# Counting graph edges in narrower destination ranges, with slots loaded by two queues

## The chip, the cores and the metric

The kernel runs on one core of one Trainium2 chip. The metric is the device time of one execution in microseconds (us). The core's engines work side by side and wait for each other by semaphores: TensorE (PE in the rows; PEld is its weight load), VectorE (DVE), ScalarE (ACT), GpSimd (POOL) and SyncE (SP), which here only issues DMAs. A row's name with a q behind it (SPq, POOLq) is the engine's instruction queue, its sequencer.

## The reference

A graph attention network of three parallel layers of four heads (192 columns each) over N = 1250 nodes with 768 features, and 41,250 + 1,250 edges:

```
x1 = relu(x @ W_ah + b_ah)
for each layer:  h = x1 @ W;  e = leaky_relu(as[src] + ad[dst])
                 alpha = softmax of e over the edges of each dst
                 out[dst] = sum over edges of alpha * h[src], plus b, then relu
y   = relu(concat(three outs) @ W_out + b_out)
out = layernorm(x + y)
```

src and dst come sorted by dst. The kernel doesn't walk the edges for each head. It counts once how often each pair (src, dst) occurs, into a dense table of 1250 x 1250, and every head is then a dense masked softmax and a product over all pairs, weighted with the counts. The change concerns how that table is made, and the last output tile.

## The kernel before, in words

**Counting.** dst nodes are cut into 50 windows of WD = 25 consecutive nodes. Since edges are sorted by dst, the edges of a window are a consecutive run. VectorE finds for every window where its run starts: it takes the highest and lowest dst of 10 groups of 33 edges on each of 125 partitions (L758, L759), compares them with every window's bounds (L763 to L766), reduces (L767), and TensorE and VectorE bring the starts into a `table` in one row (L775). For each window SP then reads the start into a register (`value_load`), and issues a DMA of a slot of 1024 edges, 8 on each of 128 partitions (L339; windows 5 to 7 are loaded by ScalarE's queue, L572). A slot is longer than the run; edges outside the window match nothing. The longest run of a window, to whole groups, has 957 edges here.

The slots come in seven batches of 2 to 10 windows, each with one semaphore. When a batch has landed, VectorE makes key columns from all its edges (`key_columns`, seven small operations, L804 to L812): a key for src within its block of 125 and one for the place of (dst, block of src) in a window's 250 columns, which need two key columns, since a one-hot has 125 places. Then one instruction per window (`one_hots`, L817) writes one-hot vectors in f16, 12 blocks of 125 x 2, into one of two buffers. TensorE multiplies them (`edge_products`, L1071): 8 products of 125 x 250 sum the counts in PSUM, and an identity product (L1082) adds the self edges. Two windows share a PSUM bank; ScalarE copies it to the table `cntT` as 16-bit integers (L538) and writes a mask of empty pairs into a ring `stage` (L542), which TensorE turns by blocks of 125 dst (`mask_block`, L1090), ScalarE evacuating the result (L548, L551).

**Beside it.** TensorE's instruction order is written out by hand. Between windows stand steps of x1 = x W_ah (L1106, two instructions each, evacuated at L559, L560), 108 in all: 12 ahead of the first window, three for every four windows, and the rest behind the last. The order is fixed: a step behind a window waits when the window waits. VectorE, when its last one-hots are made, reduces the weights to score vectors (L790, 136 times, fed by SP's loads of W at L328 that stand behind the slots on SP). The scores (L1143) need both x1 and the score vectors. Then come the products h = x1 W in six parts (L1162), beside which VectorE takes the maximum of masked scores (L904, 100 times), then the pairs of heads (L1240), and the output product (L1311).

**The extra turn.** Should a run be longer than its slot, a loop (`more_counts`) goes over all windows again. It is written without a branch: where nothing is left it makes one turn for window 0 which adds zeros. It stands after the first tile of h: SP loads a slot, VectorE makes keys and one-hots, TensorE multiplies, VectorE adds the counts (L867) and makes the mask (L869), TensorE turns it, ScalarE writes it. TensorE does most products of the next h tile within the turn.

**The end.** The output has 10 tiles of 125 rows. For each, TensorE makes 108 products of 384 columns (18 blocks of features, two halves, three products of split numbers), VectorE adds the bias (L1042), takes the maximum with 0 and adds x (L1047), takes statistics of two halves (L1051), and normalises (L1058); SP stores.

POOL's queue makes constants at the start, and stores the heads' outputs (L499) in the pair loop. In the functions that follow are the lines that the change touches.

## Time and profile before

| | us |
|---|---|
| median of three runs | 990.22 |
| lowest, highest of the runs | 989.37, 992.16 |
| the profiled execution | 991.79 |
| its span (first to last instruction) | 990.0 |
| TensorE busy | 959.0 |
| VectorE busy | 760.2 |
| ScalarE busy | 365.5 |
| GpSimd busy | 22.0 |

The rows further down come from the profiled execution. Its time is 1.8 us more than its span, the part in front of and behind the instructions, and 1.57 above the median. Times in rows count from the span's start. Busy times are unions of what an engine's instructions cover; a matmul's end is modelled, and consecutive matmuls overlap, so the distance from start to start is the better measure of what one costs. A number in brackets with an arrow is idle time in front of the instruction and what ended it.

### The profile page before, as it was taken

The page shows a single profiled execution, that of the slowest core. Times are in us where ns is not written, and L with a number is a line of the kernel's source. Part 1 is how long each engine was busy: PE and PEld are TensorE (multiplying, and loading weights), DVE is VectorE, ACT ScalarE, POOL GpSimd, SP SyncE. Part 2 cuts the span into 40 slices and gives each one's busy share as a digit, 9 for nine tenths or more (in the row PEclk, how much of TensorE's full clock was granted, in tenths as well). Part 3 has the DMA queues.
Part 4 walks back from the last instruction along what each step waited for, and adds up shares of the span by engine and source line. Part 5 has one row for each costly group of instructions (what it writes and reads, how often), then busy time and mean ns, then how long its engine had stood idle before and what let it go on. Part 6 is the DMA issues. An engine that isn't in the chain of part 4 may idle for free. (4 is left out here: it accounts for less than half of the span.)

```text
span 990.0 us, 14405 instructions
## 1 busy us (share of the span) xinstructions
PE 959.0 (97%) x5560; PEld 889.9 (90%) x5560; DVE 760.2 (77%) x1062; ACT 365.5 (37%) x524; POOL 22.0 (2%) x34
## 2 busy tenths in 40 slices
PE   6899999999999999999999999999999999999996
PEld 3667764999999999999999999999999869999996
DVE  5999998799999749997998998988878183233232
ACT  1344433112222234555555465465464461001000
POOL 1000000000000000001001000010010000000000
PEclk9999999999999999999999999999999999999999
DMA  5123172254344381216317135138632163223211
GB/s 184 23 55 144 34 249 72 99 162 156 96 159 130 112 234 63 81 50 130 91 39 167 53 89 118 52 90 287 192 92 72 46 185 127 104 80 109 76 32 32
DMA packets 54361, 108.10 MB, mean 109 GB/s; under 512 B 10684, under 2 KB 37917, under 8 KB 53158
## 3 DMA queue, kind: packets, MB, share of 16 engines
q1 hardware_dynamic: 36740, 66.34, 21.9%
q0 software_dynamic: 4048, 18.60, 7.5%
q10 hardware_dynamic: 13522, 22.47, 7.0%
q8 instruction: 34, 0.56, 0.2%
q14 instruction: 17, 0.14, 0.0%
HBM read 80.31 MB, written 27.08 MB: 108 GB/s over the span
## 5 line engine op out<-in xcount | busy, mean ns | idle before, releaser
L1240 PE MATMUL ps<-R_W 125*125 125x193 f32 x2400 | 397.8, 327 | 5.0 <-ACT R_XIN L679 3.9
L1240 PEld LDWEIGHTS ps<-R_W 125*125 125x125 f32 x2400 | 391.3, 188 | 8.7 <-ACT R_XIN L679 7.6
L664 ACT ACTIVATE R_W<-R_EXP,s 125x1250 f32<-125x1250 f32 x120 | 161.2, 1344 | 162.8 <-PE ps L1240 98.3
L945 DVE SCALAR_TENSOR_TENSOR R_W<-R_W,R_CNT 125x1250 f32<-125x1250 f32 x120 | 174.5, 1454 | 3.9 <-DVE R_EXP L934 2.0
L904 DVE CUSTOM_DVE_ANT_0 R_ROWS<-R_MASK,R_ROWS 125x1250 bf16<-125x1250 bf16 x100 | 138.5, 1452 | 3.7 <-ACTq L617 3.7
L1162 PE MATMUL ps<-Wl_hi,x_hi 128*125 128x384 f32 x360 | 122.4, 340 | 0.0
L1162 PE MATMUL ps<-Wl_hi,x_lo 128*125 128x384 f32 x360 | 122.0, 339 | 0.0
L1162 PE MATMUL ps<-Wl_lo,x_hi 128*125 128x384 f32 x360 | 121.9, 339 | 0.0
L1311 PE MATMUL ps<-Wo_hi,xs_hi 128*125 128x384 f32 x324 | 109.5, 338 | 0.3 <-PE ps L1289 0.3
L1311 PE MATMUL ps<-Wo_lo,xs_hi 128*125 128x384 f32 x324 | 109.2, 337 | 0.0
L1311 PE MATMUL ps<-Wo_hi,xs_lo 128*125 128x384 f32 x324 | 109.2, 337 | 0.0
L934 DVE SCALAR_TENSOR_TENSOR R_EXP<-R_EXP,s 125x1250 f32<-125x1250 f32 x60 | 90.8, 1515 | 21.1 <-DMA R_EXP<-u_dram 14.1
L934 DVE SCALAR_TENSOR_TENSOR R_EXP<-R_X,s 125x1250 f32<-125x1250 f32 x60 | 90.6, 1510 | 18.4 <-ACT R_W L664 18.0
L1042 DVE TENSOR_TENSOR R_EXP<-ps,R_EXP 125x768 f32<-125x768 f32 x10 | 9.6, 957 | 100.9 <-PE ps L1311 100.9
L817 DVE TENSOR_TENSOR R_EXP<-R_EXP 128x3000 f16<-128x3000 f16 x50 | 83.3, 1717 | 3.7 <-PE ps L1082 2.6
L637 ACT COPY R_HOUT<-ps 125x384 f32<-125x384 f32 x60 | 28.9, 481 | 142.4 <-PE ps L1162 142.0
L1106 PE MATMUL ps<-R_W 128*128 128x500 f32 (+1 forms) x180 | 74.0, 544 | 6.8 <-DMA R_W<-in_xT 6.8
L1071 PEld LDWEIGHTS ps<-R_EXP 128*125 128x125 f16 x400 | 46.0, 139 | 25.2 <-issue 13.1
L1162 PEld LDWEIGHTS ps<-Wl_hi,x_hi 128*125 128x125 f32 x360 | 67.2, 187 | 0.5 <-issue 0.4
L1162 PEld LDWEIGHTS ps<-Wl_lo,x_hi 128*125 128x125 f32 x360 | 67.0, 186 | 0.0
L1162 PEld LDWEIGHTS ps<-Wl_hi,x_lo 128*125 128x125 f32 x360 | 67.0, 186 | 0.0
L1071 PE MATMUL ps<-R_EXP 128*125 128x250 f16 x400 | 54.9, 280 | 7.8 <-DVE R_EXP L817 7.6
(143 smaller groups left out, 799.4 us busy)
## 6 DMA issues: line engine op xcount, KB each, us to landing
xs_dram<-R_XIN POOLq DMA_DIRECT2D x18, 625.0 KB, 9.3
h_dram<-R_HOUT ACTq DMA_DIRECT2D x30, 336.0 KB
R_W<-h_dram SPq DMA_DIRECT2D x12, 840.0 KB
R_ROWS<-as_dram SPq DMA_DIRECT2D x12, 625.0 KB, 4.4
R_EXP<-u_dram SPq DMA_DIRECT2D x6, 1250.0 KB, 6.4
R_X<-u_dram SPq DMA_DIRECT2D x6, 1250.0 KB, 5.6
R_ROWS<-in_W_all SPq DMA_DIRECT2D x18, 384.0 KB, 3.2
Wo_sb<-in_W_out POOLq DMA_DIRECT2D x1, 6912.0 KB, 27.9
```

Source lines behind the costliest of these rows:

```text
L637: nc.scalar.copy(h_out[:, slot, t % 2 * HALF:(t % 2 + 1) * HALF], bank((2 * c + t) % 4)[0:PT, 0:HALF]).then_inc(S["h_sb"], 1)
L664: nc.scalar.activation(prob[r % PSLOTS], expo[:, r % XSLOTS], ACT.Exp, bias=s02[:, r % NT, ds(2 * p + r // NT, 1)]).then_inc(S["exp_done"], 1)
L817: return nc.vector.tensor_tensor(slot.rearrange("p (b q c) -> p b q c", b=blocks, c=EPR), cols.unsqueeze(1).broadcast_to((KP, blocks, PT * ...
L904: nc.vector.tensor_tensor_reduce(out=masked[:, i % 2], in0=mask[:, b], in1=asB[0:PT, hh % 2], scale=1.0, scalar=NOBODY, op0=ALU.add, op1=A ...
L934: nc.vector.scalar_tensor_tensor(out=expo[:, r % XSLOTS], in0=uB[q][0:PT, 0], scalar=s08[:, r % NT, ds(2 * p + q, 1)], in1=uB[q][0:PT, 1], ...
L945: nc.vector.scalar_tensor_tensor(out=prob[r % PSLOTS], in0=prob[r % PSLOTS], scalar=HUGE, in1=cntT[:, r % NT], op0=ALU.min, op1=ALU.mult). ...
L1042: ins = nc.vector.tensor_tensor(yt[:, i].rearrange("p (c f) -> p c f", c=2), y_ps, boB.rearrange("p (c f) -> p c f", c=2), ALU.add)
L1071: ins = mm(acc, o[:, h, 2, :, c], o[:, h, 0:2, :, c].rearrange("p g q -> p (g q)"), start=(first and h == 0 and c == 0), stop=(last and h ...
L1106: ins = mm(bank(5 + i % 3)[:, 0:w], W_ah_sb[m][:, k], xT[g][:, k], start=(k == 0), stop=(k == KT - 1))
L1162: ins = mm(place, xx[:, k, t * PT:(t + 1) * PT], ww[n][:, k], start=(k == 0 and i == 0), stop=(k == blocks[-1] and i == 2), skip_group_che ...
L1240: ins = mm(ps[0:PT, o:o + HW], prob[r % PSLOTS][:, t * PT:(t + 1) * PT], hB[:, q, j], start=(j == 0 and t % 2 == 0), stop=(j == NT - 1), s ...
L1311: ins = mm(ps[0:PT, o:o + HALF], xx[i][:, k], ww[:, k, half], start=(k == 0 and n == 0), stop=(k == OK - 1 and n == 2))
```

## The change

The dst nodes are cut into 105 ranges of 12 (the last of 2) instead of 50 of 25, and a slot has 512 edges, 4 on each partition. A range has 120 columns, so one key column for dst is enough, and a key batch has six operations. One VectorE instruction makes the one-hots of two ranges (a unit, 8 blocks of 125 x 2), and TensorE makes 4 products of 120 columns for each range, with one or two identity products; four ranges share a PSUM bank. There are nine batches instead of seven. The first half of each batch is loaded by SP, the second by POOL, each with its own semaphore, and VectorE waits for both; ScalarE loads none. The starts are found with 16-bit numbers, whose window bounds are copied out beforehand, and the final reduction becomes four pairwise maxima. POOL writes the block numbers of the extra turn with twenty small instructions instead of one.

The extra turn takes 2048 edges with 16 chunks, and may touch two blocks of dst, so it makes two masks; TensorE's products of the next two h tiles are spread over its waits. On these edges the longest run to whole groups has 495, so it is again one turn that adds zeros.

The last output tile is made in two parts, of 512 and of 256 columns, one after the other, and VectorE treats the first while TensorE makes the second.

```diff
-WD = 25
-NW = N // WD
+WD = 12
+NW = -(-N // WD)
+NP = NW * WD
 MC = NT * WD
-CPW = 8
+UNITS = [(w, min(w + 2, NW)) for w in range(0, NW, 2)]
+NU = len(UNITS)
+BANKS = [(w, min(w + 4, NW)) for w in range(0, NW, 4)]
+NG = len(BANKS)
+CPW = 4
...
+MORE_CPW = 16
+MORE = KP * MORE_CPW
...
+BLOCKS = CPW // EPR * 2
+BATCHES = [(0, 4), (4, 8), (8, 16), (16, 28), (28, 40), (40, 54), (54, 70), (70, 88), (88, NW)]
...
+LAST = ((0, BANK), (BANK, D))
...
+        def load_slot(eng, w, signal):
+
+            start = eng.value_load(table[0:1, ds(w, 1)], min_val=0, max_val=EDGES)
+            eng.dma_start(e8[:, ds(w, 1)].rearrange("p o i s -> p (o i s)"),
+                          edges[ds(start, SLOT)].rearrange("(p i) s -> p (i s)", i=CPW)).then_inc(signal, 16)
 
...
             for i, (w0, w1) in enumerate(BATCHES):
-                with sp.Fori(w0, min(w1, ACT_SLOTS[0]) if i == 1 else w1) as w:
-                    start = sp.value_load(table[0:1, ds(w, 1)], min_val=0, max_val=EDGES)
-                    sp.dma_start(e8[:, ds(w, 1)].rearrange("p o i s -> p (o i s)"),
-                                 edges[ds(start, SLOT)].rearrange("(p i) s -> p (i s)", i=CPW)).then_inc(win_in[i], 16)
+                with sp.Fori(w0, (w0 + w1) // 2) as w:
+                    load_slot(sp, w, win_in[i])
...
-            nc.gpsimd.iota(block_no[:].rearrange("o (b i) -> o b i", b=NT), pattern=[[1, NT], [0, NW // NT]], base=0,
-                           channel_multiplier=0).then_inc(S["consts_made"], 1)
-
+            for second in range(2):
+                for b in range(NT):
+                    in_b = [w for w in range(NW) if in_block(w * WD + second * (WD - 1)) == b]
+                    ins = nc.gpsimd.iota(block_no[0:1, second * NW + in_b[0]:second * NW + in_b[-1] + 1],
+                                         pattern=[[0, len(in_b)]], base=b, channel_multiplier=0)
+            ins.then_inc(S["consts_made"], 1)
+
+            pool.wait_ge(S["table_sb"], 1)
+            for i, (w0, w1) in enumerate(BATCHES):
+                with pool.Fori((w0 + w1) // 2, w1) as w:
+                    load_slot(pool, w, win_in_pool[i])
...
-            with act.Fori(*ACT_SLOTS) as w:
-                start = act.value_load(table[0:1, ds(w, 1)], min_val=0, max_val=EDGES)
-                act.dma_start(e8[:, ds(w, 1)].rearrange("p o i s -> p (o i s)"),
-                              edges[ds(start, SLOT)].rearrange("(p i) s -> p (i s)", i=CPW)).then_inc(win_in[1], 16)
...
+            nc.vector.tensor_copy(win_lo_g, over_g(win_lo))
+            link(nc.vector.tensor_copy(win_hi_g, over_g(win_hi)))
...
+            nc.vector.tensor_tensor(reaches[:, 0], over_w(highest), win_lo_g, ALU.is_ge)
+            link(nc.vector.tensor_tensor(reaches[:, 1], win_hi_g, over_w(lowest), ALU.is_ge))
             nc.vector.tensor_tensor(reaches[:, 0], reaches[:, 0], over_w(to_end), ALU.mult)
             link(nc.vector.tensor_tensor(reaches[:, 1], reaches[:, 1], over_w(group_end), ALU.mult))
-            nc.vector.tensor_reduce(reach.rearrange("p s w -> p (s w)"), reaches.rearrange("p s w g -> p (s w) g"),
-                                    axis=AX.X, op=ALU.max).then_inc(S["reach_sb"], 1)
+            rows = lambda v: v.rearrange("p s w g -> p (s w) g")
+            link(nc.vector.tensor_tensor(rows(reach4), rows(reaches)[:, :, 0:4], rows(reaches)[:, :, 4:8], ALU.max))
+            link(nc.vector.tensor_tensor(rows(reach2), rows(reach4)[:, :, 0:2], rows(reach4)[:, :, 2:4], ALU.max))
+            link(nc.vector.tensor_tensor(rows(reach_g), rows(reach2), rows(reaches)[:, :, 8:GP], ALU.max))
+            nc.vector.tensor_tensor(reach.rearrange("p s w -> p (s w)"), rows(reach_g)[:, :, 0], rows(reach_g)[:, :, 1],
+                                    ALU.max).then_inc(S["reach_sb"], 1)
...
-                nc.vector.scalar_tensor_tensor(out=k3[:, :, :, 2], in0=j, scalar=-float(PT), in1=halves(s),
+                nc.vector.scalar_tensor_tensor(out=k2[:, :, :, 1], in0=j, scalar=-float(PT), in1=s,
                                                op0=ALU.mult, op1=ALU.add)
-                link(nc.vector.scalar_tensor_tensor(out=t, in0=halves(d), scalar=float(NT), in1=j, op0=ALU.mult, op1=ALU.add))
-                at = first.unsqueeze(2).broadcast_to((KP, count, CPW)).rearrange("p w (h c) -> p w h c", c=EPR)
-                link(nc.vector.tensor_tensor(k3[:, :, :, 0], t, at, ALU.subtract))
-                link(nc.vector.tensor_scalar(k3[:, :, :, 1], k3[:, :, :, 0], -float(PT), None, ALU.add))
...
+            def one_hots(key, slot, blocks):
...
-                dve.wait_ge(win_in[i], 16 * (w1 - w0))
-                key_columns(e8[:, w0:w1], keys[:, w0:w1], win_at[:, w0:w1], w1 - w0, key_room, link)
-                for w in range(w0, w1):
-                    if w >= ONES:
-                        dve.wait_ge(S["win_done"], w - ONES + 1)
-                    one_hots(keys[:, w], ones[:, w % ONES]).then_inc(S["ones_ready"], 1)
+                dve.wait_ge(win_in[i], 16 * ((w0 + w1) // 2 - w0))
+                dve.wait_ge(win_in_pool[i], 16 * (w1 - (w0 + w1) // 2))
+                key_columns(e8[:, w0:w1], keys[:, w0:w1], win_at[:, w0:w1], w1 - w0, CPW, key_room, link)
+                for un in range(w0 // 2, -(-w1 // 2)):
+                    wa, wz = UNITS[un]
+                    if un >= ONES:
+                        dve.wait_ge(S["win_done"], un - ONES + 1)
+                    one_hots(keys[:, wa:wz].rearrange("p w k -> p (w k)"), ones[:, un % ONES, 0:(wz - wa) * BLOCKS * PT * EPR],
+                             (wz - wa) * BLOCKS).then_inc(S["ones_ready"], 1)
...
-                        one_hots(keys[:, 0], ones_more).then_inc(S["more_ones"], 1)
...
-                        nc.vector.tensor_scalar(stage_more, cntT[:, :, ds(block_of(dve, w) * PT, PT)], 0.0, None,
-                                                ALU.is_equal).then_inc(S["more_stage"], 1)
+                        for second in range(2):
+                            dve.wait_ge(S["more_mm"], 2 * nth + second + 1)
+                            nc.vector.tensor_scalar(stage_more, cntT[:, :, ds(block_of(dve, w, second) * PT, PT)], 0.0, None,
+                                                    ALU.is_equal).then_inc(S["more_stage"], 1)
 
...
+                y_ps = ps[0:PT, (1 - i) * 2 * BANK:(2 - i) * 2 * BANK]
+                if t < NT - 1:
+                    parts = [((0, D), halves(y_ps)[:, :, 0:HALF], halves(yt[:, i]), halves(boB))]
+                else:
+                    parts = [((f0, f1), y_ps[:, f0:f1], yt[:, i, f0:f1], boB[:, f0:f1]) for f0, f1 in LAST]
+                for n_part, ((f0, f1), y_part, yt_part, bo_part) in enumerate(parts):
+                    dve.wait_ge(S["y_ps"], t + 1 + n_part)
+                    nc.vector.tensor_tensor(yt_part, y_part, bo_part, ALU.add).then_inc(S["y_sum"], 1)
+                    dve.wait_ge(S["y_sum"], t + 1 + n_part)
+                    nc.vector.scalar_tensor_tensor(out=yt[:, i, f0:f1], in0=yt[:, i, f0:f1], scalar=0.0,
+                                                   in1=xres[:, i, f0:f1], op0=ALU.max, op1=ALU.add).then_inc(S["res_used"], 1)
+                    dve.wait_ge(S["res_used"], t + 1 + n_part)
+                    if t == NT - 1:
+                        ins = nc.vector.bn_stats(stats[:, n_part], yt[:, i, n_part * HALF:(n_part + 1) * HALF])
+                if t < NT - 1:
+                    for c in range(2):
+                        ins = nc.vector.bn_stats(stats[:, c], yt[:, i, c * HALF:(c + 1) * HALF])
...
-                        ins = mm(acc, o[:, h, 2, :, c], o[:, h, 0:2, :, c].rearrange("p g q -> p (g q)"),
-                                 start=(first and h == 0 and c == 0), stop=(last and h == CPW // EPR - 1 and c == EPR - 1), skip_group_check=True)
+                        ins = mm(acc, o[:, h, 1, :, c], o[:, h, 0, 0:MC, c], start=(first and h == 0 and c == 0),
+                                 stop=(last and h == chunks // EPR - 1 and c == EPR - 1), skip_group_check=True)
...
+            def unit(u):
+
+                if u % 2 == 0 and u >= 4:
+                    pe.wait_ge(S["acc_free"], u // 2 - 1)
+                    pe.wait_ge(S["stage_sb"], u // 2 - 1)
+                pe.wait_ge(S["ones_ready"], u + 1)
+                for i, w in enumerate(range(*UNITS[u])):
+                    each = BLOCKS * PT * EPR
+                    edge_products(acc_cols(w), ones[:, u % ONES, i * each:(i + 1) * each], CPW, w % 4 == 0, False)
+                    own = acc_cols(w).rearrange("p (x j) -> p x j", j=NT)
+                    d0, d1 = w * WD, min(w * WD + WD, N)
+                    cuts = sorted({d0, d1} | {d for d in range(PT, N, PT) if d0 < d < d1})
+                    for a, z in zip(cuts, cuts[1:]):
+                        ins = mm(own[:, a - d0:z - d0, a // PT], ident16[0:PT, 0:PT], ident16[0:PT, a % PT:a % PT + z - a],
+                                 start=False, stop=(z == d1), skip_group_check=True)
+                ins.then_inc(S["win_done"], 1)
...
                     with pe.Fori(0, each) as w:
                         nth = t * NW + w
+                        h_products(0, 1, range(KT // 2))
                         pe.wait_ge(S["more_ones"], nth + 1)
-                        edge_products(bank(7)[0:PT, 256:256 + MC], ones_more, True, True).then_inc(S["more_ps"], 1)
-                        h_products(0, 1, range(KT - 1))
-                        pe.wait_ge(S["more_stage"], nth + 1)
-                        pe.wait_ge(S["more_mask"], 2 * nth + 1)
+                        edge_products(bank(7)[0:PT, 256:256 + MC], ones_more, MORE_CPW, True, True).then_inc(S["more_ps"], 1)
+                        h_products(0, 1, range(KT // 2, KT - 1))
+                        pe.wait_ge(S["more_stage"], 2 * nth + 1)
+                        pe.wait_ge(S["more_mask"], 4 * nth + 1)
+                        mask_block(stage_more, 4, S["more_mm"])
+                        h_products(0, 2, range(KT - 2))
+                        pe.wait_ge(S["more_stage"], 2 * nth + 2)
+                        pe.wait_ge(S["more_mask"], 4 * nth + 3)
                         mask_block(stage_more, 4, S["more_mm"])
...
+                    o = (1 - i) * 2 * BANK
+                    for f0, f1 in LAST:
+                        for k in range(OK):
+                            ins = y_products(t, k, ps[0:PT, o + f0:o + f1], slice(f0, f1))
+                        ins.then_inc(S["y_ps"], 1)
```

## Rows read from the trace of the kernel before

**Rows 1.** The page, busy time and share of the span by engine.

```profile
PE 959.0 (97%) x5560; PEld 889.9 (90%) x5560; DVE 760.2 (77%) x1062; ACT 365.5 (37%) x524; POOL 22.0 (2%) x34
```

**Rows 2.** The timeline where counting ends (start, us, instruction).

```profile
115.85 0.35 DVE L790 CUSTOM_DVE_ANT_0 R_EXP<-R_ROWS 128x192 bf16<-128x192 f32 x1
...
116.98 3.60 PE L1106 MATMUL ps<-R_W 128*128 128x500 f32 x8
...
155.18 2.55 DVE L875 TENSOR_TENSOR Wl_lo<-R_W,Wl_hi 128x2304 fp32r<-128x2304 f32 x1
155.61 12.79 PE L1143 MATMUL ps<-R_X,u_place 128*24 128x500 f32 x36
```

**Rows 3.** The timeline, VectorE's key columns and one-hots within counting.

```profile
63.30 0.23 DVE L804 CAST R_EXP<-R_EXP 128x160 f32<-128x160 int32 x1
...
64.98 11.72 DVE L817 TENSOR_TENSOR R_EXP<-R_EXP 128x3000 f16<-128x3000 f16 x7
...
107.70 8.24 DVE L817 TENSOR_TENSOR R_EXP<-R_EXP 128x3000 f16<-128x3000 f16 x5
```

**Rows 4.** The timeline, TensorE's windows, a step of x W_ah and a mask block.

```profile
61.47 1.08 PE L1106 MATMUL ps<-R_W 128*128 128x500 f32 x2
...
62.39 1.07 PE L1071 MATMUL ps<-R_EXP 128*125 128x250 f16 x8
...
63.44 1.12 PE L1071 MATMUL ps<-R_EXP 128*125 128x250 f16 x8
...
114.22 0.75 PE L1090 MATMUL ps<-ident,R_ROWS 125*125 125x125 f16 x10
...
114.80 1.07 PE L1071 MATMUL ps<-R_EXP 128*125 128x250 f16 x8
```

**Rows 5.** SP's loop over slots: timeline, then durations, starts and landing by line.

```profile
13.65 70.50 SPq L339 DMA_DIRECT2D R_EXP<-in_edges  x47
...
L339 SPq MOVE R_EXP<-in_edges x47: 29/29/29, 13.6 to 83.7; - x47
...
L337 SPq ALU_OP  x47: 32/37/48, 14.1 to 84.2; - x47
...
DMA to landing us min/median/max: 1.5/1.7/5.4
```

**Rows 6.** A DMA of POOL and its sequencer's operations around it; a value load of ScalarE.

```profile
454.27 0.96 POOL L499 DMA_DIRECT2D xs_dram<-R_XIN  x1 [3.15 <-ACT R_XIN L690]
...
L499 POOLq MOVE xs_dram<-R_XIN x1: 29/29/29, 453.7 to 453.7; - x1
...
L498 POOLq ALU_OP  x1: 32/32/32, 454.3 to 454.3; - x1
...
15.83 1.28 ACT L559 ACT_TABLE_LOAD   x1 [15.71 <-PE ps L1106]
...
L571 ACTq TENSOR_LOAD <-table x1: 487/487/487, 16.4 to 16.4; - x1
```

**Rows 7.** The timeline, the reduction that ends the search for starts.

```profile
9.52 1.20 DVE L767 TENSOR_REDUCE R_CNT<-R_CNT 125x100 f32<-125x1000 f32 x1
```

**Rows 8.** TensorE's waits for one-hots: timeline; busy time and granted clock (PEclk) after.

```profile
26.68 1.37 PE L1071 MATMUL ps<-R_EXP 128*125 128x250 f16 x8 [2.37 <-DVE R_EXP L817]
...
28.00:32.00 4.00, 4.00 (x15) 2.46 (x14) 2.54 (x3) 0.66 (x2) 0.00 (x0) 0.65 0.08 6
...
174.04 1.87 PE L1071 MATMUL ps<-R_W 128*125 128x250 f16 x8 [1.10 <-DVE R_W L817]
```

**Rows 9.** The timeline, the last tile's chain, a short sum, and ten transposes.

```profile
982.39 0.96 DVE L1042 TENSOR_TENSOR R_EXP<-ps,R_EXP 125x768 f32<-125x768 f32 x1 [14.43 <-PE ps L1311]
...
984.38 1.02 DVE L1051 BATCH_NORM_STATS2 stats<-R_EXP 125x6 f32<-125x384 f32 x2
...
176.06 0.42 DVE L867 TENSOR_TENSOR R_CNT<-ps,R_CNT 125x250 f32 x1 [2.07 <-PE ps L1071]
...
787.58 1.29 PE L1254 MATMUL ps<-ident,R_XIN 125*128 125x125 f32 x10
```

More of the change, by code:

```diff
@@ L166, in gnn_program @@
             W_ah_sb.append(v)
-        key_t, o = view(R_W, o, KP, (CPW * max(z - a for a, z in BATCHES),))
+        key_t, o = view(R_W, o, KP, (CPW * WIDEST,))
         stage, o = view(R_ROWS, 0, PT, (NT, RING), f16)
@@ L174, in gnn_program @@
         W_ah_sb.append(v)
-        key_j, o = view(R_ROWS, o, KP, (CPW * max(z - a for a, z in BATCHES),))
-        ones, o = view(R_EXP, 0, KP, (ONES, BLOCKS * PT * EPR), f16)
+        key_j, o = view(R_ROWS, o, KP, (CPW * WIDEST,))
+        ones, o = view(R_EXP, 0, KP, (ONES, 2 * BLOCKS * PT * EPR), f16)
+        o = KT * HALF
         e8, o = view(R_EXP, o, KP, (NW, CPW, 2), i32)
@@ L279, in gnn_program @@
         win_in = [sem(f"win_in{i}") for i in range(len(BATCHES))]
+        win_in_pool = [sem(f"win_in_pool{i}") for i in range(len(BATCHES))]
         asB_in = [sem("asB_in0"), sem("asB_in1")]
@@ L793, in reduce_v, with key_columns @@
                                                        ).then_inc(S["v_made"], 1)
-            def key_columns(raw, out, first, count, room, link):
-                wide = count * CPW
+            def key_columns(raw, out, first, count, chunks, room, link):
+                wide = count * chunks
                 e8f = room[0][:, 0:2 * wide].rearrange("p (w s i) -> p w s i", w=count, s=2)
-                d, s = e8f[:, :, 0], e8f[:, :, 1]
+                halves = lambda v: v.rearrange("p w (h c) -> p w h c", c=EPR)
+                d, s = halves(e8f[:, :, 0]), halves(e8f[:, :, 1])
@@ L811, in key_columns @@
-                link(nc.vector.tensor_tensor(k3[:, :, :, 0], t, at, ALU.subtract))
-                link(nc.vector.tensor_scalar(k3[:, :, :, 1], k3[:, :, :, 0], -float(PT), None, ALU.add))
-            def one_hots(key, slot):
-                blocks = BLOCKS
+                link(nc.vector.scalar_tensor_tensor(out=t, in0=d, scalar=float(NT), in1=j, op0=ALU.mult, op1=ALU.add))
+                at = halves(first.unsqueeze(2).broadcast_to((KP, count, chunks)))
+                link(nc.vector.tensor_tensor(k2[:, :, :, 0], t, at, ALU.subtract))
@@ L1064, in _, with edge_products @@
             pe.wait_ge(S["consts_made"], 4)
[L1066 to L1069 removed]
+            def edge_products(acc, ones, chunks, first, last):
+                o = ones.rearrange("p (h g q c) -> p h g q c", g=2, q=PT, c=EPR)
+                for h in range(chunks // EPR):
                     for c in range(EPR):
[L1071 to L1073 removed]
@@ L1293, in _, with y_products @@
             pe.sem_inc(S["y_ps"], 1)
+            def y_products(t, k, place, half):
+                i = t % 2
+                for n, (xx, ww) in enumerate(((xs_hi, Wo_hi), (xs_hi, Wo_lo), (xs_lo, Wo_hi))):
+                    ins = mm(place, xx[i][:, k], ww[:, k, half],
+                             start=(k == 0 and n == 0), stop=(k == OK - 1 and n == 2))
+                return ins
             for t in range(1, NT):
```

228 lines of the change are left out of this document (110 added, 118 removed).

## The prediction

> **What bounds the kernel now.** I read the page first: TensorE is busy for 97% of the span [rows 1]. So a change pays only where it shortens TensorE's own list or a wait in front of it, and what is won early reaches the end if nothing later waits on a clock of its own. Then I read the order of time around the counting stage. VectorE makes its last one-hots and turns to the score vectors (L790) at 115.85; TensorE leaves the last window at 116.98 [rows 2]. VectorE then needs until 155.18 for the score vectors, 39.3 us, and TensorE needs until 155.61 for the remaining steps of x W_ah, 38.6 us [rows 2]. The scores (L1143) need both, so the two lists end together: a gain in counting reaches the scores only by the slower of the two.
>
> Inside counting, VectorE's one-hots follow each other without a gap, 8.24 us for five, so (8.24 - 1.7) / 4 = 1.63 us from start to start; a batch of key columns costs 64.98 - 63.30 = 1.68 [rows 3]. A window costs TensorE 63.44 - 62.39 = 1.05, a step of x W_ah 62.39 - 61.47 = 0.92, and a mask block 114.80 - 114.22 = 0.58 [rows 4]. Over 50 windows VectorE has 50 x 1.63 + 7 x 1.6 = 93, TensorE 50 x 1.05 + 37 x 0.9 + 9 x 0.6 = 91: both are full. SP, which feeds them, is not: its 47 loads of slots start at 13.65 and are all out by 84.15 [rows 5], long before the last window.
>
> **One-hots and products.** An instruction now writes 2,000 elements a partition for two windows, where it wrote 3,000 for one. If all of the 1.63 scales it takes 1.09; if as much of it is fixed as one of the seven small operations of a key batch takes, 1.68 / 7 = 0.24, it takes 1.17. I take 1.12. 53 units and nine batches of six operations (1.68 x 6 / 7 = 1.4 for the wide ones, 1.35 on average): 59.4 + 12.2 = 71.6 us, 21 less than now. TensorE: eight products of 120 columns for eight of 250, and two or three small identity products for one. The nearest row is the mask block: ten f16 products of 125 columns with their weight loads in 0.58, so 0.058 each; I take 8 x 0.058 + 2.2 x 0.1 = 0.68 a unit (bounds: 0.58, if every one goes at 0.058, and 1.05 x 10 / 9 = 1.17, if the count of instructions sets it; it is nearest to the mask block, of the same type and almost the same width). With 39 steps of x W_ah (0.92, the six narrow ones 0.5) and nine mask blocks: 36 + 33.4 + 5.5 = 75 us. ScalarE evacuates 27 banks of 480 columns for 25 of 500: no change.
>
> **Loading by two queues.** This is the step on which all hangs. 105 slots instead of 50 are loaded, 52 by SP and 53 by POOL, whose queue was empty here. SP's interval is (70.50 - 0.35) / 46 = 1.525 us [rows 5]; a value load, register work, the DMA and a branch, waiting for nothing. For POOL the trace has no such loop. Its sequencer goes on from the MOVE before a DMA to the next operation in about 0.55 us (453.7 to 454.3, the DMA starting at 454.27), SP's in about 0.5 (13.6 to 14.1) [rows 5, 6]. The next operation runs while the DMA's 0.96 us on the engine have just begun, so the 0.96 lies beside the next turn of the loop. A value load too runs beside its engine's work: ScalarE's began at 16.4 under a table load of 15.83 to 17.11 [rows 6]. So POOL's interval p = 1.525 + 0.05 = 1.575. Lower end 1.49 (SP's own steady pace, estimated from the first part of the same row, and no extra), upper end 1.575 + 0.95 = 2.5 (all of the DMA's engine time in series); I take the value from the row of the queue's own sequencer. Landing: 1.7 for SP [rows 5], and 0.95 more for POOL, so 2.6. Behind the slots on SP stand the loads of W for the score vectors; they now start at about 94 instead of 84, still before VectorE comes to them. Behind them on POOL stands nothing before the middle of the h products. ScalarE loses three loads that nothing waited for.
>
> The table that both queues wait for comes later: four pairwise maxima over 1,890 elements replace the reduction of 1.20 [rows 7]; at 0.54 ns an element plus 0.2 each 1.8 us, so +0.6 (bounds 0 and 1.2). The four comparisons have twice the elements at half the bytes, and I take them as equal. The copies of the window bounds lie before the edges land, and POOL's nineteen more constants before the table; without that cover they would cost a few us at the start. The first slot starts at 14.3 instead of 13.65.
>
> The last batch has nine units and starts when the 53rd POOL slot has landed: 14.3 + 52 p + 2.6 = 98.8. The batches before it are short of slots as well (the eighth lands at 14.3 + 43 x 1.575 + 2.6 = 84.6), so TensorE comes to it with little behind it. The wait added for the second queue stands in front of the key columns, and behind it on VectorE all one-hots, for which TensorE waits in its fixed order, x W_ah steps included. From there VectorE needs 1.4 + 9 x 1.12 = 11.5 and TensorE 12.3 (9 x 0.68, three narrow and four wide x W_ah steps, two mask blocks) behind a first one-hot; with two buffers VectorE ends about 13 after landing: 111.9. TensorE would leave counting at 113.5 with two steps fewer ahead (113.5 + 36.9 = 150.4), VectorE's score vectors end at 111.9 + 39.3 = 151.2. The scores start at 151.2 instead of 155.6 at the latest, limited by VectorE: by 115.85 - 111.9 = **3.9 us** earlier.
>
> One more cost hides here. Where TensorE idled 2.37 us for a one-hot, the granted clock of the stretch after it was 0.65, a mix of its two levels, 1.2 and 2.4 GHz [rows 8]. Waiting for slots will bring such stretches at batch starts. While slots are the bound they cost nothing; in the last two batches one would cost up to 1.7. The 13 us above hold about 0.7 of it.
>
> **The extra turn.** It is a no-op turn on these edges before and after. Now TensorE idles 1.10 us for its one-hots and runs on a slowed clock behind (eight products in 1.87) [rows 8]. After the change nine h products, 1.6 us, stand in that wait; the one-hots are 4,000 elements, 0.5 longer. Sixteen narrow products cost about what eight wide ones do, the second mask block 0.6 and its wait some tenths more, partly covered by twelve h products that are work of the stage anyhow. Between +1.1 (no slowed clock) and -1.5 (a second wait, and VectorE's masks later by 2 for the stage behind); I take **0.5 us gained**.
>
> **The last tile.** After the last product come sum, max-add (0.96 each) and two statistics (1.02) over 768 columns [rows 9]. Of these 256 columns and one statistic remain: a sum of 250 columns from PSUM took 0.42 [rows 9], so 2 x 0.54 + 0.51 = 1.6 less; the first part's share lies under TensorE's second. TensorE has the same columns in as many products. Were the 256 wide ones bound by their weight loads, the nearest row is ten f32 transposes in 1.29, 0.113 each [rows 9], less than the 0.12 that 256 columns take; at most 0.16 (54 x 0.04 = 2.1 lost). I take **1.5 us gained**.
>
> **Sum.** 3.9 + 0.5 + 1.5 = 5.9 us off the profiled execution's 991.79: 985.9. That execution stands 1.57 above the median of the runs, 990.22; so 984.3. In terms of p the gain is 87.85 - 52 p: zero at p = 1.69.
>
> **Rivals.**
> *POOL is slower than SP* (ends on the other side). If half of the DMA's engine time is not covered, p = 2.0, counting ends at 134 and the kernel takes 990.2 + 16 = 1006; if all, 1032. It decides from p = 1.75 on. For it: no row shows POOL in a tight loop, and the sum has only 0.11 us a slot in hand. Against it: the sequencer runs ahead [rows 6]. 15%.
> *POOL's DMAs wait for VectorE.* If an issue waits for the one-hot instruction that runs, on average half of 1.12, p = 2.1 and the kernel takes 1012. Against it: the POOL DMA at 454 us, in the pair loop that keeps VectorE on two-input operations, took 0.96 [rows 6]. The Trainium skill (SBUF — State Buffer, Who interferes with whom) says that descriptors written by GpSimd starve while VectorE holds the port the two share, and that two-input elementwise operations take only its read side; by its first half this rival would come, by its second not, and the row agrees with the second. 7%.
> *A little slower*, p near 1.70, where a loop's start or SP's later, slower loads count fully: the gains cancel and it takes 990.8. 15%.
> *Slots come sooner*, both queues at 1.49: counting ends at 107.5 and the scores move by 8.3; 980. For it: SP's first loads. Against: TensorE's 75 us then bind. 11%.
>
> **Chances and range.** The forecast holds 52%; its own range is 982 to 987. This kernel's measurement tells about 0.3%, 3 us, from no change. Faster: forecast and sooner slots, 63%; same 15%; slower 22%. The range: 979 takes in the sooner slots, 1003 goes to p = 1.94, which leaves out most of the two slow rivals, some 14%, and some 5% below.
>
> **What would show it.** Right: one-hots of 2,000 elements at 1.1 us, VectorE's idle time in front of a batch's key columns ended by a DMA of edges, POOL's loads 1.55 to 1.6 apart, score vectors starting at 111 to 113, TensorE's mean clock in counting below 1.0, no TensorE wait in front of the extra turn's products, and a chain from the last tile's sum to its normalisation that is 1.6 us shorter. Wrong: POOL's loads over 1.7 apart, or products of 120 columns at more than 0.1 us, which would make TensorE the bound.

## The result and the profile after

The change makes the kernel 2.7 us faster: 988.43 us (median of 20 runs, 986.79 to 992.17) against 991.12 for the kernel before on the same chip; the ratio is 0.9975, its 95% interval 0.9966 to 0.9983. So it is faster, since the interval leaves out 1, but by less than the 0.3% that the prediction called no change. It had forecast 984.3, a gain of 5.9 on the 990.22 that it started from. The profiled execution took 989.36, its span is 987.1 (990.0 before).

The page's busy times after the change, against [rows 1]: TensorE and VectorE lost 12 and 17 us of work, GpSimd has 30 more.

```profile
PE 946.7 (96%) x5662; PEld 874.0 (89%) x5662; DVE 742.9 (75%) x1076; ACT 367.7 (37%) x534; POOL 52.3 (5%) x107
```

The timeline where counting ends (start, duration, instruction, idle time before it), against [rows 2]:

```profile
98.81 2.31 DVE L863 TENSOR_TENSOR R_EXP<-R_EXP 128x2000 f16<-128x2000 f16 x2 [0.87 <-PE ps L1145]
102.49 0.30 DVE L851 CAST R_EXP<-R_EXP 128x136 f32<-128x136 int32 x1 [1.37 <-DMA R_EXP<-in_edges]
...
114.61 0.68 DVE L863 TENSOR_TENSOR R_EXP<-R_EXP 128x1000 f16<-128x1000 f16 x1 [0.71 <-PE ps L1145]
115.21 0.35 DVE L837 CUSTOM_DVE_ANT_0 R_EXP<-R_ROWS 128x192 bf16<-128x192 f32 x1
...
154.63 12.77 PE L1206 MATMUL ps<-R_X,u_place 128*24 128x500 f32 x36 [1.34 <-issue]
```

VectorE gets the last batch's slots at 102.49 and turns to the score vectors at 115.21, where 111.9 was forecast and 115.85 was before. The score vectors take as long as before, and TensorE, which now has its share done, stands idle for 1.34 us in front of the scores (the row names no releaser, but VectorE's last score vector ends at 154.5). The scores start 0.98 us earlier, not 3.9. Of the other two gains: the pair stage starts at 364.21 (365.83 before), so the extra turn gave 0.64; and the last tile:

```profile
980.61 0.28 PE L1367 MATMUL ps<-Wo_hi,xs_lo 128*125 128x256 f32 x1
980.93 0.42 DVE L1099 TENSOR_TENSOR R_EXP<-ps,R_EXP 125x256 f32<-125x256 f32 x1 [4.30 <-PE ps L1367]
981.39 0.42 DVE L1101 SCALAR_TENSOR_TENSOR R_EXP<-R_EXP,R_W 125x256 f32<-125x256 f32 x1
981.85 0.56 DVE L1105 BATCH_NORM_STATS2 stats<-R_EXP 125x6 f32<-125x384 f32 x1
...
983.92 0.76 SPq L474 DMA_DIRECT2D out<-R_XIN  x2
```

From the start of the last product to the store it is 3.31 us, 4.89 before ([rows 9], the last product at 982.02 and the store at 986.91): 1.58 gained. So 1.0 + 0.6 + 1.6 make 3.2; 0.2 of it is lost between the pair stage (1.62 earlier) and the last product (1.41 earlier), and the span shrank by 2.9. What is missing against the forecast is missing in counting, between the slots and VectorE.

The two queues of slots, and what stands behind them on SP (timeline; SP's row spans all its 52 loads):

```profile
15.78 77.49 SPq L339 DMA_DIRECT2D R_EXP<-in_edges  x52
93.49 1.31 SPq L360 DMA_DIRECT2D R_ROWS<-in_W_all  x3
94.84 0.43 SPq L352 DMA_DIRECT2D R_HOUT<-in_a_all  x1
...
16.41 0.72 POOL L339 DMA_DIRECT2D R_EXP<-in_edges  x1 [10.04 <-issue]
...
95.78 0.54 POOL L339 DMA_DIRECT2D R_EXP<-in_edges  x1 [0.98 <-issue]
```

GpSimd kept pace: (95.78 - 16.41) / 52 = 1.526 us from slot to slot. Its last slot was issued at 95.78 and VectorE had it at 102.49, 6.7 us later; the landing times of these loads are 1.5 / 1.9 / 6.6 (shortest, median, longest). In between, from 94 to 100, the DMA engines were nearly full (stretch, busy times of PE, PEld, DVE, ACT and POOL, granted clock, DMA share, GB/s):

```profile
92.00:94.00 2.00, 2.00 (x24) 1.62 (x23) 1.82 (x2) 0.81 (x3) 0.54 (x1) 1.00 0.09 5
94.00:96.00 2.00, 2.00 (x15) 1.08 (x14) 2.00 (x3) 0.80 (x2) 0.76 (x2) 1.00 0.80 216
96.00:98.00 2.00, 2.00 (x23) 1.49 (x22) 1.71 (x2) 1.26 (x3) 0.32 (x1) 1.00 0.92 318
98.00:100.00 2.00, 1.95 (x27) 1.56 (x25) 1.19 (x2) 2.00 (x5) 0.00 (x0) 1.00 0.98 351
100.00:102.00 2.00, 1.84 (x23) 1.72 (x24) 1.12 (x2) 1.07 (x4) 0.00 (x0) 1.00 0.30 114
102.00:104.00 2.00, 1.06 (x12) 0.83 (x11) 1.34 (x7) 1.94 (x4) 0.00 (x0) 1.00 0.00 0
```

SP, done with its own slots, issues three loads of W (384 KB each) and one of 768 KB from 93.49 on, and GpSimd's last 4 KB slots land when these are through: the 768 KB, issued at 94.84, land 7.2 us later, at 102.0, the last slot at 102.4. The same happened once before: ScalarE's load of the second group of x (1.5 MB), and the batch behind it (timeline, then stretches):

```profile
67.11 0.33 ACTq L561 DMA_DIRECT2D R_W<-in_xT  x1
...
74.25 0.23 DVE L851 CAST R_EXP<-R_EXP 128x128 f32<-128x128 int32 x1 [4.81 <-DMA R_EXP<-in_edges]
```

```profile
68.00:70.00 2.00, 2.00 (x24) 1.37 (x22) 1.20 (x1) 2.00 (x5) 0.54 (x1) 1.00 1.05 282
70.00:72.00 2.00, 1.31 (x10) 0.50 (x7) 0.00 (x0) 0.44 (x1) 0.86 (x2) 1.00 0.95 398
72.00:74.00 2.00, 0.00 (x0) 0.00 (x0) 0.00 (x0) 0.00 (x0) 0.75 (x2) 1.00 0.45 108
```

For two microseconds neither TensorE nor VectorE does anything. Last, the search for starts, which ends in the first slot at 15.78, 2.1 later than before:

```profile
9.88 0.63 DVE L811 TENSOR_TENSOR R_CNT<-R_CNT 125x840 f16<-125x840 f16 x1
...
11.96 0.75 PE L1178 MATMUL ps<-ident,R_CNT 125*105 125x125 f32 x2 [0.58 <-DVE R_CNT L814]
12.75 0.42 DVE L818 TENSOR_REDUCE ab<-ps 105x2 f32<-105x250 f32 x1 [0.84 <-PE ps L1178]
...
13.41 0.51 PE L1181 MATMUL ps<-ident,ab 105*1 105x105 f32 x2 [0.70 <-DVE ab L820]
...
14.31 0.26 DVE L822 TENSOR_SCALAR table<-ps 1x105 int32<-1x105 f32 x1 [0.95 <-PE ps L1182]
```

The four maxima take 11.91 - 9.88 = 2.0 (the reduction took 1.2), TensorE's transposes 0.8 and its row products 0.9 (0.4 and 0.3 before, for 50 windows). Most of the last two differences does not come with the windows. In the profile of experiment 12, whose search for starts is the same, the same products are faster:

```profile
12.47 0.46 PE L1179 MATMUL ps<-ident,R_CNT 125*105 125x125 f32 x2 [0.97 <-DVE R_CNT L815]
13.63 0.34 PE L1182 MATMUL ps<-ident,ab 105*1 105x105 f32 x2 [0.70 <-DVE ab L821]
...
14.19 0.26 DVE L823 TENSOR_SCALAR table<-ps 1x105 int32<-1x105 f32 x1 [0.61 <-PE ps L1183]
```

From the first transpose to the table it is 1.72 us there, 2.35 here and 1.46 before (10.77 to 12.23). The granted clock reads 1.00 for all three, so the rows do not show what made TensorE slower here.

### The profile page after: what moved, and what is told of

Read it like the earlier page. It is cut to its first block and busy times, and to the rows that moved or that the text cites. A ratio compares the mean times of both kernels' runs of the same rounds, so it can differ in the third digit from the quotient of the medians.

```text
span 987.1 us, 15188 instructions
## 1 busy us (share of the span) xinstructions
PE 946.7 (96%) x5662; PEld 874.0 (89%) x5662; DVE 742.9 (75%) x1076; ACT 367.7 (37%) x534; POOL 52.3 (5%) x107
## 5 line engine op out<-in xcount | busy, mean ns | idle before, releaser
L1367 PE MATMUL ps<-Wo_hi,xs_hi 128*125 128x384 f32 (+2 forms) x324 | 109.5, 338 | 0.3 <-PE ps L1357 0.3
L1367 PE MATMUL ps<-Wo_lo,xs_hi 128*125 128x384 f32 (+2 forms) x324 | 109.5, 338 | 0.0
L1367 PE MATMUL ps<-Wo_hi,xs_lo 128*125 128x384 f32 (+2 forms) x324 | 109.2, 337 | 0.0
L1099 DVE TENSOR_TENSOR R_EXP<-ps,R_EXP 125x768 f32<-125x768 f32 (+2 forms) x11 | 9.7, 884 | 99.1 <-PE ps L1367 99.1
L1169 PE MATMUL ps<-R_W 128*128 128x500 f32 (+1 forms) x180 | 76.4, 556 | 7.7 <-DMA R_W<-in_xT 7.7
L863 DVE TENSOR_TENSOR R_EXP<-R_EXP 128x2000 f16<-128x2000 f16 (+1 forms) x53 | 60.8, 1187 | 9.0 <-PE ps L1145 8.3
L1128 PEld LDWEIGHTS ps<-R_EXP 128*125 128x125 f16 x420 | 37.0, 149 | 34.0 <-issue 20.3
L783 ACT ACTIVATE rstd<-mv,epsc 125x1 f32<-125x1 f32 x10 | 3.0, 298 | 158.6 <-DVE mv L1110 158.6
```

The lines of the kernel that those rows point to most:

```text
L863: return nc.vector.tensor_tensor(slot.rearrange("p (b q c) -> p b q c", b=blocks, c=EPR), cols.unsqueeze(1).broadcast_to((KP, blocks, PT * ...
L1128: ins = mm(acc, o[:, h, 1, :, c], o[:, h, 0, 0:MC, c], start=(first and h == 0 and c == 0), stop=(last and h == chunks // EPR - 1 and c == ...
L1169: ins = mm(bank(5 + i % 3)[:, 0:w], W_ah_sb[m][:, k], xT[g][:, k], start=(k == 0), stop=(k == KT - 1))
L1367: ins = mm(place, xx[i][:, k], ww[:, k, half], start=(k == 0 and n == 0), stop=(k == OK - 1 and n == 2))
```

## The experiments

All medians stand beside the kernel before on the same chip (991.12, 991.05, 991.08 and 990.17 in the four sets of runs). Theory 1 is that the big loads hold up the slots; its rivals are named in each expectation. Gains and losses against the change are differences from its median, 988.43. The intervals of the ratios of experiments 1, 2 and 3 overlap with that of the change, so their 1 to 1.5 us rest on the traces as well.

**1. W waits for the slots.**

```diff
+            sp.wait_ge(win_in_pool[-1], 16 * (BATCHES[-1][1] - sum(BATCHES[-1]) // 2))
             for l in range(LAYERS):
```

> SP waits, after its last slot, until GpSimd's slots of the last batch have landed, before it issues the loads of W. Theory 1 (the last slots land late because SP's loads of W fill the DMA engines in front of them): the last key columns start at 98.5 instead of 102.49 (95.78, the last issue on GpSimd's queue, and 2.0 to 2.7), VectorE ends counting near 111.2 instead of 115.21, the scores start near 150.6 instead of 154.63, and the kernel takes about 984.4 instead of 988.4. Theory 2 (GpSimd's queue itself is slow to land its last slots, whatever SP does): key columns still at 102.5, the loads of W 9 us later, no gain, 988.4 or a little more.

987.0 us, ratio 0.9966 (0.9955 to 0.9976). Timeline of this kernel, SP behind its slots, VectorE's last batch and TensorE's scores:

```profile
97.65 1.30 SPq L360 DMA_DIRECT2D R_ROWS<-in_W_all  x3
...
99.48 2.31 DVE L864 TENSOR_TENSOR R_EXP<-R_EXP 128x2000 f16<-128x2000 f16 x2 [0.87 <-PE ps L1146]
101.71 0.29 DVE L852 CAST R_EXP<-R_EXP 128x136 f32<-128x136 int32 x1
...
152.94 12.77 PE L1207 MATMUL ps<-R_X,u_place 128*24 128x500 f32 x36 [1.39 <-issue]
```

SP's wait ended before 97.65, so the last slot, issued at 95.71, landed in 1.9 us instead of 6.7. That settles why it was late: theory 2 is out. But the gain is 1.4, not 4. In the trace the scores start 1.7 us earlier than in the change. VectorE no longer waits for slots at 101.71; it comes there no sooner, because it was held up at 74 to 75 as in the change (75.10 here), and TensorE, whose buffers it waits for, has had next to no idle time since 78.

**2. SP takes two slots more of the last batch.**

```diff
+MIDDLE = [(a + z) // 2 for a, z in BATCHES]
+MIDDLE[-1] += 2
...
-                with sp.Fori(w0, (w0 + w1) // 2) as w:
+                with sp.Fori(w0, MIDDLE[i]) as w:
...
```

> In the last batch SP loads 11 slots and GpSimd 6, instead of 8 and 9, so GpSimd issues its last one near 92.8 and SP near 95.9, with the loads of W behind it on SP's own queue. Theory 1: last key columns near 98, counting ends near 110.7, about 984.0. Theory 2: GpSimd's last slots land 6.7 us after 92.8, at 99.5, about 985.4 however W is loaded. A third theory, that the table's late start (15.78 instead of 13.65) is what the forecast lacked, gives only the 2 x 0.75 us of a shorter GpSimd list at most, 987.

987.26 us, ratio 0.9964 (0.9951 to 0.9977): the same as in 1. The last key columns start at 101.19, again without a wait, and the slots issued from 92 on landed in 1.5 to 1.9 us, so theory 2 is out here too. The time is the one that the third theory named, but not for its reason: with no wait for slots left, the length of GpSimd's list does not set it. VectorE ends counting 2.3 us ahead of the change, but its score vectors only 1.0 ahead, because it waits 2.4 us for a W tile on the way (1.2 in the change): part of such a gain is given back there.

**3. The last tile in one part** (`t < NT - 1` becomes `t < NT`, in the three places where parts are chosen).

> The last output tile made in one part, as before the change. Theory (the split is worth what the chain from the last product to the store got shorter, 4.89 to 3.31): 1.5 us slower, 989.9. Rival (the two parts cost TensorE as much as VectorE saves): 988.4.

989.69 us, ratio 0.9987 (0.9978 to 0.9996): 1.3 slower than the change. From the sum to the store 4.52 us as before, 2.99 in the change.

**4. The extra turn without its filling.**

```diff
-                        h_products(0, 1, range(KT // 2))
                         pe.wait_ge(S["more_ones"], nth + 1)
...
-                        h_products(0, 1, range(KT // 2, KT - 1))
+                        h_products(0, 1, range(KT - 1))
...
-                        h_products(0, 2, range(KT - 2))
...
```

> The extra turn with its 2048 edges and two masks, but without the h products ahead of its one-hots and between the two masks; all fifteen of the second tile stand between the products and the first mask, as before the change. Theory (the filling is worth what TensorE then idles: about 1.5 us for the one-hots, 1.2 more for the second mask): 2.6 us slower, 991.0. Rival (VectorE's maxima behind the turn set the time, not TensorE's idle): 988.4.

992.09 us, ratio 1.0009 (0.9997 to 1.0022): 3.7 slower than the change. Timeline of TensorE, the turn's products and the second mask:

```profile
174.48 1.85 PE L1128 MATMUL ps<-R_W 128*125 128x120 f16 x16 [1.48 <-DVE R_W L863]
...
182.54 0.79 PE L1153 MATMUL ps<-ident,R_EXP 125*125 125x125 f16 x10 [2.11 <-ACT R_MASK L594]
```

The idle times are 1.48 + 2.11, where the change has 0.95: 2.6, as expected. Of the other microsecond, 0.7 is the sixteen products behind the 1.48, which take 1.85 instead of 1.12; the granted clock of 170 to 180 is 0.83, 1.00 in the change. The rest is not shown. From the start of the scores to the pair stage it is 213.6 us, 209.6 in the change and 210.2 before.

**5 and 12. x in pieces, alone.**

```diff
-                elif i + 2 - KT < len(GROUPS) - 1:
-                    load_x(i + 3 - KT)
...
                     counts_out(un // 2)
+                    piece = (un - 5) // 2
+                    if 0 <= piece < 2 * KT and un % 2:
+                        load_x(1 + piece // KT, piece % KT)
...
```

> ScalarE loads the second and third group of x in twelve pieces (250 and 125 KB) spread over twenty-three units, instead of 1.5 MB and 750 KB at once; SP's loads of W as in the change. Theory 1 (each big transfer delays the slots behind it; VectorE's 4.81 us wait ahead of the batch at 74.25 comes from the 1.5 MB load, and the batch at 102.49 from W): that wait nearly goes, the batch starts near 71, VectorE comes to the last batch near 98 and there waits for the slots as before, until 102.5; 988.0 to 988.4, no gain by itself. Theory 2 (that wait is the slots' own pace, nothing delays them): no change anywhere, 988.4. Both give the same time; the wait tells them apart.

> The pieces of x alone, a second time, since their median of 990.3 was 1.9 above the change while their profiled run was the fastest of its set. If that is the kernel's and not chance: again near 990, and a profile of a typical run shows where the slots land later than in the first. If chance: 988.0 to 988.8.

990.3 us, ratio 0.9998 (0.9986 to 1.0010), and again 990.52, 1.0001 (0.9992 to 1.0010): slower than the change by some 2, which neither theory had. The batch that began at 74.25 begins at 72.22 with no wait, and at 71.46 with 0.68 in the second profile, so the 1.5 MB load was its cause. What it costs at the last batch is to be seen in the second profile, VectorE's rows and the stretches around them:

```profile
102.82 0.29 DVE L852 CAST R_EXP<-R_EXP 128x136 f32<-128x136 int32 x1 [5.67 <-DMA R_EXP<-in_edges]
```

```profile
100.00:102.00 2.00, 0.00 (x0) 0.00 (x0) 0.00 (x0) 0.39 (x2) 0.00 (x0) 0.71 0.45 181
102.00:104.00 2.00, 0.00 (x0) 0.00 (x0) 1.08 (x5) 0.00 (x0) 0.00 (x0) 0.50 0.00 0
...
108.00:110.00 2.00, 2.00 (x14) 1.73 (x14) 1.21 (x2) 1.00 (x2) 0.00 (x0) 0.50 0.00 0
110.00:112.00 2.00, 2.00 (x15) 1.67 (x15) 1.49 (x2) 0.29 (x1) 0.00 (x0) 0.73 0.00 0
```

The kernel arrives early at the last batch and waits there 5.67 us for slots that W holds up as before. TensorE idles 6.6 us in one piece, until 105.66, and the granted clock of 102 to 110 is the lower of its two levels, 1.2 GHz; in the change it idled 2.3 us there, and of the stretches behind only 106 to 108 was wholly at that level. VectorE ends counting at 116.44, 1.2 later than in the change: 0.3 because the slots land later, 0.9 because it takes longer from there on. In the first profile, of a run of 988.15 that was the fastest of its twelve, the wait was 3.50, TensorE idled 4.4, and counting ended at 114.66. So this accounts for 1.2 of the 2 us; the rest is not shown.

**6. x in pieces, and W waits for the slots** (the edits of 5 and 1).

> The pieces of x and SP's wait for GpSimd's last slots ahead of the loads of W together. Theory 1: last key columns near 98.3, counting on VectorE ends near 110, the kernel takes 983.6, more than the sum of the two alone (1.4 from the wait, 0 to 0.4 from the pieces). Theory 2 (the rest of the loss is TensorE's and VectorE's own list from 74 on, whatever the slots do): 987.0, as with the wait alone.

983.88 us, ratio 0.9928 (0.9911 to 0.9945). The last key columns start at 98.83, no DMA in front of them:

```profile
98.83 0.29 DVE L853 CAST R_EXP<-R_EXP 128x136 f32<-128x136 int32 x1
...
109.99 0.68 DVE L865 TENSOR_TENSOR R_EXP<-R_EXP 128x1000 f16<-128x1000 f16 x1 [0.71 <-PE ps L1147]
```

One cure gave 1.4, the other cost 2, both give 4.5: near the 983.6 of theory 1. The profiled run took 987.0, 3.1 more than the median. In it TensorE idled 2.63 us in front of the scores, the granted clock of 152 to 154 was 0.50, and the scores took 14.46 us instead of 12.77.

**7, 8 and 9. The loops over slots written out**, with the wait of 1; with the pieces of 5 as well; and alone. The places in the table and in the tile of slots become constants with it.

```diff
-                with sp.Fori(w0, (w0 + w1) // 2) as w:
+                for w in range(w0, (w0 + w1) // 2):
...
-                with pool.Fori((w0 + w1) // 2, w1) as w:
+                for w in range((w0 + w1) // 2, w1):
...
```

> The loops over slots on SP and GpSimd written out, so that no loop counter, branch or computed address stands between two loads; with SP's wait ahead of the loads of W. Theory 3 (the rate of issue bounds counting): the interval falls from 1.51 to about 1.2, the last slot is issued near 79, all waits for edges but the first go, and counting ends where TensorE's own list ends, near 107: 981 to 983. Theory 1 (the big transfers' delays bound it): the interval falls as well, but the slots behind the 1.5 MB load still land late; 985 to 986.

> Written-out loops, pieces of x and the wait ahead of W together. If issue rate and transfers both cost time: counting ends near 105, 979 to 981. If either one alone bounds it, no better than the better of the two with one of them.

> The loops written out, without SP's wait ahead of the loads of W, and x loaded as in the change. Theory 3 (with slots issued faster than TensorE uses them, a late landing is covered by slots already there): VectorE comes to the last batch at 86 as with the wait, the last slots land near 83 behind W, 972.4. Theory 1 (big transfers in front of slots cost their time wherever they fall): the last key columns wait some 3 us, 975 to 976.

972.45, 971.89 and 972.11 us; ratios 0.9814 (0.9796 to 0.9832), 0.9807 (0.9789 to 0.9825) and 0.9809 (0.9790 to 0.9828): 19 us faster than before, and no difference between the three. Of the kernel in 7, the loads' durations (shortest, median, longest in ns; first and last start), then the timeline:

```profile
L339 POOL DMA_DIRECT2D R_EXP<-in_edges x53: 535/535/713, 15.7 to 76.6; - x53
...
L339 SPq DMA_DIRECT2D R_EXP<-in_edges x52: 332/333/861, 15.1 to 72.0; - x52
```

```profile
86.14 0.29 DVE L852 CAST R_EXP<-R_EXP 128x136 f32<-128x136 int32 x1
...
137.49 12.77 PE L1207 MATMUL ps<-R_X,u_place 128*24 128x500 f32 x36 [1.50 <-issue]
```

Without a loop's counter, branch and computed addresses GpSimd issues a slot every 1.17 us and SP every 1.12. The last slot is issued 9.5 us before VectorE comes to it, so it does not matter any more what W and x do to them: in 9 the slots issued from 72 on still take 4.3 to 6.0 us to land, and the time is that of 7 and 8. Counting is now bound by TensorE, busy 9.3 to 9.8 of every 10 us from 30 to 80, with VectorE close behind (8.7 to 9.6). The gain is larger than theory 3 had, since TensorE's list is done near 100 and not at 107.

**10. The kernel before with SP's loop written out.**

```diff
-                with sp.Fori(w0, min(w1, ACT_SLOTS[0]) if i == 1 else w1) as w:
+                for w in range(w0, min(w1, ACT_SLOTS[0]) if i == 1 else w1):
```

> The kernel before the change with SP's loop over its 50 wide slots written out, nothing else. Theory 3 as it stands (the rate of issue bounds only the changed kernel; before, VectorE's own one-hots do): slots all issued near 66 instead of 84, no wait in front of the one-hots changes after the first two batches, 989.5 to 991.1. Rival (slots were scarce before as well): 985 or less.

991.05 us, ratio 0.9995 (0.9986 to 1.0004). SP is done with its slots at 67 instead of 84, and VectorE turns to the score vectors at 115.82, before 115.85. So the rate of issue was no bound before; the change made it one.

**11. Every start read twice.**

```diff
+            eng.value_load(table[0:1, ds(w, 1)], min_val=0, max_val=EDGES)
             start = eng.value_load(table[0:1, ds(w, 1)], min_val=0, max_val=EDGES)
```

> The change with every start read twice from the table in both loops: the same slots, each some 0.45 us later (the second read and its checks of the register), nothing else. If the interval sets the end one for one, as the forecast's term 52 p says: interval 1.96 instead of 1.51, last slot issued near 119, counting ends near 138, 1011. If the sequencers have room or TensorE's list bounds counting: 988 to 990.

1017.94 us, ratio 1.0276 (1.0262 to 1.0290). GpSimd's interval and VectorE's last batch:

```profile
L340 POOL DMA_DIRECT2D R_EXP<-in_edges x53: 535/535/716, 16.6 to 124.6; - x53
```

```profile
130.59 0.30 DVE L852 CAST R_EXP<-R_EXP 128x136 f32<-128x136 int32 x1 [6.27 <-DMA R_EXP<-in_edges]
```

The interval is 2.08, the last slot is issued 28.8 us later than in the change, and the kernel takes 29.5 us more: one for one. The last slot lands 6.0 us after its issue, behind W again.

## Why the prediction was wrong, point by point

**What bounds the kernel** before: right, in that the slots did not (experiment 10). In the trace before, VectorE's rows show 2.7 us of idle time between 23 and 115.85.

**One-hots and products**: right. 1.11 us from one-hot to one-hot (four in 4.53, one 1.20), 1.12 forecast; TensorE does a unit in 0.58 (two from 86.22 to 87.38), 0.68 forecast. The work per slot did fall as much as the change meant it to.

**The interval p and the term 52 p**: right, and p a little better, 1.526 for 1.575. Experiment 11 shows the term's slope. The two rivals that held GpSimd to be slow fell: its DMA is 0.54 us on the engine, not 0.96, and the next was issued on time while VectorE ran one-hots without a break. The Trainium skill (SBUF — State Buffer, Who interferes with whom) says that two-input elementwise operations of VectorE take only the read side of the port that it shares with GpSimd, and infers that they leave GpSimd's descriptors alone for that reason; the trace agrees that they do, with a slot every 1.53 us under one-hots, and does not show the reason.

**The step that failed** is in "Loading by two queues": "Landing: 1.7 for SP, and 0.95 more for POOL, so 2.6", and with it "Behind the slots on SP stand the loads of W ...; they now start at about 94 instead of 84, still before VectorE comes to them", an edit costed at nothing. I asked whether W would come in time, not whom it would hold up. While one queue carried the slots, W stood behind all of them; with two, the queue that ends first sends 1.9 MB ahead of the other's last 4 KB. Without W the last slot lands in 1.9 (experiment 1). The sign stood in [rows 5], where the longest landing is 5.4: that slot was issued at 71.7, behind ScalarE's load of 1.5 MB at 70.80, and the prediction went by the median, 1.7. The last batch was forecast to be there at 98.8. Measured against that: first slot of GpSimd at 16.41 for 14.3, +2.1; interval, 52 x (1.526 - 1.575) = -2.5; landing 6.7 for 2.6, +4.1; 102.5 together. The 13 us behind it were 12.7.

**A second assumption** failed with it: that TensorE would come to the last batch "with little behind it", and that VectorE would so stand ready for the last slots. Experiment 1 shows that it would not, and experiment 6 why: the load of x at 67.11 had delayed an earlier batch by 4.8 us, and the list from there on was full. In experiment 1 TensorE idles 5.35 us in front of that batch, the granted clock of 76 to 80 is 0.50, and the 17 units from there to the last batch take 26.6 us (75.10 to 101.71). In experiment 6 it idles 0.67, every stretch from 70 to 86 is 1.00, and they take 24.8 (74.00 to 98.83). Only with both loads out of the way does the time come to the forecast's, and that is in part luck. 983.88 stands beside 991.05 for the kernel before, 7.2 less and not 5.9, and the last batch starts at the forecast's 98.8 without waiting for a slot, where the forecast had it wait.

**The start** was mis-sized, 2.1 for 0.65: the maxima cost 0.8 more than the reduction (0.6 forecast), the comparisons indeed no more than before, but from TensorE's first small product to the table it is 0.9 more, which the sum left out. Some 0.3 of that comes with the 105 windows; in the other 0.6 TensorE was slower than in experiment 12, for a reason that no row shows. The edges landed 0.3 later besides.

**The extra turn**: 0.64 gained for 0.5. It is the balance of two large terms: the bigger turn costs about 3, its filling saves 3.7 (experiment 4; 3.4 and 4.0 by its trace).

**The last tile**: 1.58 by the trace and 1.3 by experiment 3, for 1.5.

**The rivals.** The time came out between the forecast and the rival "a little slower" (990.8), but not by its mechanism: p was not the cause. "Slots come sooner" named 980 and TensorE as the next bound. With slots at 1.12 and 1.17 TensorE is the bound, as it said, and the kernel takes 972; what 1.49 alone would give was not run.

**The signs.** One-hots, waits ended by DMAs of edges, the clock in counting (0.73 in 70 to 80), the extra turn and the last chain came as named; the start of the score vectors did not, and POOL's loads came at 1.53, just below the 1.55 to 1.6. Neither sign of being wrong came: both ask for the rate of a queue or an engine, and none for the landing.

## What to carry to other kernels

When a change makes the work for each transfer smaller, the loop that issues transfers can become the bound, as here: price it from start to start, over all turns, and see what the loop itself (counter, branch, computed address) takes of it. When transfers are shared between two queues, look at what stands behind the shorter one; it starts early, and a small transfer of the other queue can land only behind it (6.7 us here, for 1.9). When a landing time is taken from a row, look at its longest too, and at what was under way then. A wait that is taken away at one place and found again at another can cost more there, if TensorE then idles in one long piece and comes back at the lower clock (experiments 5 and 12).

## What the runs showed of the hardware

A 4 KB load that lands in 1.9 us takes 6.0 to 6.7 beside 1.9 MB on another engine's queue. The Trainium skill (DMA: Bandwidth & Descriptors, Queues, rings and completion order) says that each DMA engine takes turns between queues, packet by packet; by that the slot would have waited for some packets only, where here it landed at 102.4, 0.4 us behind the last of the big loads; the DMA share, 0.98 in 98 to 100, is nothing from 101.6 on. No row read here shows which packets went first, so this stays open.

The load of a slot is issued every 1.51 (SP) to 1.53 us (GpSimd) in a loop, and every 1.12 to 1.17 with the loop written out, only the address in memory still read from the table; a second read of the table in the loop costs 0.55.

In front of the last batch TensorE idled 6.6 us in one run of the pieces alone, and the granted clock of 102 to 110 was 0.50; it idled 2.3 in the change, and only 106 to 108 was 0.50; in experiments 1 and 6 it idled there for 0.8 us at most, and every stretch from 100 to 116 was 1.00. An idle time of one length does not always go with the lower clock: in front of the scores TensorE idled 2.63 us in experiment 6 and 2.59 in experiment 2, and behind that the granted clock of 152 to 154 was 0.50 in the first, and every stretch to 160 was 1.00 in the second.
